# Zeroing R on the Scalar engine, class A of group 0 filled between the weight banks, one context-weight load, ten looked-up pairs

## The chip, the cores and the metric

The kernel runs on one core of a Trainium2 chip. The metric is the device time of one execution in microseconds, as a median over runs; lower is better. In the texts PE is the tensor engine, DVE the vector engine, ACT the scalar engine, POOL the GpSimd engine and SP the engine that only issues transfers here. A DMA is a transfer; it is issued by an engine and lands later.

## The reference, cut to what matters

A recommendation model: 26 embedding fields are looked up for 512 samples, two "CIN" layers combine them, and a three-layer tower gives one number per sample. In the reference's words, with the loops left out:

```python
e = stack([tbl_0[ids[:, 0]], ..., tbl_25[ids[:, 25]]], axis=1)       # 512 x 26 x 32
x1 = einsum('bik,bjk,hij->bhk', e,  e, W1) + b1[None, :, None]       # 128 x 26 x 26 weights
x2 = einsum('bik,bjk,hij->bhk', x1, e, W2) + b2[None, :, None]       # 128 x 128 x 26 weights
z = sum(concat([x1, x2], axis=1), axis=-1)                           # 512 x 256
h = concat([z, dense_ctx], axis=1)                                   # 512 x 272
h = maximum(h @ W_top1 + b_top1, 0)                                  # 512
h = maximum(h @ W_top2 + b_top2, 0)                                  # 256
y = h @ W_top3
```

All is float32. The tables have 1,000 to 125,000 rows of 32 numbers; eight of them have 1,000 rows.

## The kernel before, in words

Since the sum over the 32 embedding positions is taken at the end, both CIN layers reduce to products of fields summed over the positions, times weights that depend on W1 and W2 alone. The kernel has therefore two parts: a **preparation** that combines W1 and W2 into weight matrices (`v_in`, `v_ac`, `wg`), and a **stage for each of four groups** of 128 samples.

**Preparation.** PE multiplies W2 by W1 (26 "mix" banks of PSUM, line 657), ACT copies each bank out (883). DVE adds mirrored entries of the copies into `vh_in` and `vh_ac` (`mixed_terms` for the two halves of the fields, `own_terms`), and PE turns these into `v_ac` (4 banks) and `v_in` (8 banks) in twelve banks in turn: a partial sum with the unmixed weights (`v_unmixed`, 674 and 677), then matmuls against the identity that add the mixed ones (`v_mixed`, 690). Four PSUM banks serve as a ring: a bank is used again only when ACT has copied the one four turns before, and the unmixed part runs three banks ahead. A warm-up of twelve matmuls (635) fills the time between the last bank and group 0.

**Gathering.** Most fields are gathered by POOL, one indirect transfer for each field and group, in order of groups (358). For fields with a 1,000-row table some are looked up by PE instead, in pairs: `OH_PAIRS` lists (group, field, field). A look-up is a matmul of a one-hot matrix of row numbers by the table laid out as 125 rows of eight entries (739); DVE then picks one entry of eight by a mask and a sum (`pick`, 519 and 523). `OH_AT` says behind which block of a group's stage PE does the look-ups for the next group. SP loads the row numbers (`octet`) and the eight tables.

**A group's stage.** DVE transposes the embeddings in parts (`PARTS`: class A is fields 0 to 12, class B fields 13 to 23, and the last two), copies them into `l` as single columns (540) and writes the products of fields beside them (558, 562). `R` holds each sample's embeddings in a block pattern: it must be zero elsewhere and is filled once for each group, by ACT for groups 0 and 1 (`fill_r`, 901, four copies for each part) and by DVE for groups 2 and 3. PE multiplies `l` by `R` in twelve blocks (711, 712 for eight of them, done in pairs; 719, 720 for four), ACT copies each block out (918, 925). Then come `z` (755, 760, 748) and the three layers of the tower (786 to 790, 809, 820), which for one group run inside the next group's stage.

**Order.** Each engine's program is written out by hand; the engines meet at semaphores only. DVE zeroes `R` with one memset (608) ahead of everything that follows the first sums of W1. `split_wt1c` cuts the 16 weight rows of the context into three bfloat16 parts (597 to 606), from eight copies of these rows that SP loads one by one (322). ACT copies out all weight banks and then fills R for group 0 (950 to 953).

## Time and profile before

| | |
|---|---|
| median of 3 runs | 156.27 us (155.42 to 156.29) |
| profiled execution | 155.39 us, span 153.6 us |
| PE busy | 141.7 us, 92% of the span |
| DVE busy | 103.3 us, 67% |
| ACT busy | 70.6 us, 46% |
| POOL busy | 78.7 us, 51%, 77.9 of it 80 gathers |
| PE's share of the chain that ended last | 66% (DVE 22%, DMA 5%) |

The span is the time from the first to the last instruction in the trace; the execution's own time is 1.79 us longer. Busy shares average over stages that have different limits, so they are read together with the chain of waits. Line numbers are those of the kernel before.

### The profile page before, as it was taken

Reading aid. Unit: us, or ns where it says so; the run is one execution under the profiler, and the core shown is the slowest. Engines: PE = TensorE matmul, PEld = TensorE weight load, DVE = VectorE, ACT = ScalarE, POOL = GpSimd, SP = SyncE. Lnnn points to the kernel's source line nnn. Section 1 sums busy time; section 2 is a strip of 40 time slices with the busy share of each in tenths; the row PEclk is TensorE's granted clock in tenths of the full one; section 3 lists DMA queues with packets and bytes.
Section 4 is the critical chain, followed back from the end, with each engine's and each line's share of the span. In section 5 each row is a group of like instructions: output and inputs, shape, how many; then the busy total and the mean of one; then the engine's idle time right before and its main releaser. Section 6 shows DMA issues by size and latency. Waiting matters only on the chain.

```text
span 153.6 us, 5416 instructions
## 1 busy us (share of the span) xinstructions
PE 141.7 (92%) x2331; PEld 128.6 (84%) x2331; DVE 103.3 (67%) x339; ACT 70.6 (46%) x176; POOL 78.7 (51%) x88
## 2 busy tenths in 40 slices
PE   6999995899984999995899999999999999999994
PEld 6979953677874889995797999998999999899992
DVE  6868999999991069999326999944999994000000
ACT  1129950324396779019335920355660055690042
POOL 3777777877777777777777777773000000000000
PEclk9999999999999999999789999999999999999999
DMA  6986434951110142200001421110212000032000
GB/s 113 380 185 159 129 131 147 250 145 50 17 15 13 17 78 61 49 13 17 9 17 17 84 72 28 15 17 9 46 35 70 0 0 4 4 74 68 4 0 1
DMA packets 8810, 9.76 MB, mean 64 GB/s; under 512 B 2961, under 2 KB 7791, under 8 KB 8481
## 3 DMA queue, kind: packets, MB, share of 16 engines
q1 hardware_dynamic: 5678, 8.07, 17.7%
q0 software_dynamic: 2560, 1.32, 6.5%
q8 instruction: 18, 0.29, 0.8%
q10 hardware_dynamic: 548, 0.04, 0.2%
q14 instruction: 6, 0.05, 0.1%
HBM read 8.37 MB, written 1.04 MB: 61 GB/s over the span
## 4 chain that ended last, share of the span: by engine, by line
PE 66%; DVE 22%; DMA 5%; issue 4%; ACT 1%; SPq 1%; DVEq 0%
PE h2y L755 11%; PE ring L711 8%; PE ring L690 6%; PE h2y L760 6%; PE ring L739 5%; PE h2y L809 5%; DMA w<-in_L_rec_W 5%; DVE l L562 5%; PE ring L719 4%; PE ring L712 4%; PE ring L677 4%; DVE emb L523 2%; PE ring L720 2%; PE ring L635 2%; DVE r L608 2%
## 5 line engine op out<-in xcount | busy, mean ns | idle before, releaser
L358 POOL DMA_INDIRECT emb<-in_tbl,idx x80 | 77.9, 973 | 25.7 <-issue 24.1
L755 PE MATMUL h2y<-t_in,v_in 128*128 128x128 f32 x208 | 24.0, 275 | 0.0
L755 PEld LDWEIGHTS h2y<-t_in,v_in 128*128 128x128 f32 x208 | 23.8, 192 | 0.2
L711 PE MATMUL ring<-r,l 64*64 64x52 f32 x512 | 18.8, 224 | 4.8 <-issue 4.6
L711 PEld LDWEIGHTS ring<-r,l 64*64 64x64 f32 x512 | 17.0, 138 | 7.4 <-issue 6.5
L918 ACT COPY t_in<-ring 128x416 f32<-128x416 f32 x32 | 15.2, 529 | 13.2 <-PE ring L712 11.8
L519 DVE TENSOR_TENSOR ctx_x<-ring,mask 128x512 f32<-128x512 f32 x10 | 6.9, 686 | 18.4 <-PE ring L739 18.2
L712 PE MATMUL ring<-r,l 64*64 64x52 f32 x512 | 19.0, 224 | 0.3 <-issue 0.3
L712 PEld LDWEIGHTS ring<-r,l 64*64 64x64 f32 x512 | 17.0, 138 | 0.0
L562 DVE TENSOR_TENSOR l<-sg_b,l 128x192 f32<-128x192 f32 (+5 forms) x72 | 16.1, 298 | 0.1
L562 DVE TENSOR_TENSOR l<-sg_a,l 128x192 f32<-128x192 f32 (+5 forms) x72 | 15.7, 297 | 0.0
L933 ACT ACTIVATE z<-h2y,kb 128x128 f32<-128x128 f32 x4 | 1.5, 368 | 30.3 <-PE h2y L760 30.3
L720 PE MATMUL ring<-r,l 128*42 128x52 f32 x256 | 12.9, 209 | 0.1
L523 DVE TENSOR_REDUCE emb<-ctx_x 128x64 f32<-128x512 f32 x12 | 12.6, 1052 | 0.4
L719 PE MATMUL ring<-r,l 128*42 128x52 f32 x256 | 12.9, 209 | 0.0
L719 PEld LDWEIGHTS ring<-r,l 128*42 128x42 f32 x256 | 12.2, 117 | 0.5 <-issue 0.3
L720 PEld LDWEIGHTS ring<-r,l 128*42 128x42 f32 x256 | 12.2, 117 | 0.3 <-issue 0.3
L760 PE MATMUL h2y<-t_ac,v_ac 106*128 106x128 f32 x104 | 12.3, 275 | 0.0
L760 PEld LDWEIGHTS h2y<-t_ac,v_ac 106*128 106x128 f32 x104 | 11.9, 192 | 0.0
L739 PE MATMUL ring<-small_tbl,octet 125*128 125x256 f32 x40 | 10.8, 400 | 0.0
L901 ACT COPY r<-l 32x416 f32<-32x416 f32 (+2 forms) x24 | 10.5, 437 | 0.3
L657 PE MATMUL ring<-w1s,w2t 128*128 128x211 f32 x52 | 9.5, 343 | 0.0
(142 smaller groups left out, 240.2 us busy)
## 6 DMA issues: line engine op xcount, KB each, us to landing
w2t<-in_L_rec_W SPq DMA_DIRECT2D x1, 1664.0 KB, 7.2
emb<-in_tbl,idx POOLq DMA_INDIRECT x80, 2.5
octet<-in_octet_ids SPq DMA_DIRECT2D x1, 1250.0 KB
wt<-in_W_top SPq DMA_DIRECT2D x2, 512.0 KB, 8.8
small_tbl<-in_tbl SPq DMA_DIRECT2D x8, 125.0 KB
gram_scratch<-t_in SPq DMA_DIRECT2D x4, 169.0 KB
gram<-gram_scratch SPq DMA_DIRECT2D x4, 126.0 KB
w<-in_L_rec_W SPq DMA_DIRECT2D x1, 338.0 KB, 7.9
```

What stands on the lines that cost most here:

```text
L358: pool.indirect_dma_start(out=emb[:, g, f * K:(f + 1) * K], out_offset=None, in_=a[f"tbl_{f}"][:, :], in_offset=bass.IndirectOffsetOnAxis( ...
L523: dve.tensor_reduce(dst, masked.rearrange("p f a d -> p f d a"), AX.X, ALU.add).then_inc(picked_out, 1)
L562: last = dve.tensor_tensor(lc(c, col, n), sgt[c][:, :, q:q + n], lc(c, SGL + p, 1).to_broadcast([P, NT, n]), ALU.mult)
L711: pe.matmul(banks[h][0:HALF, s], l[r, t, 0:HALF], fields, start=True, stop=True)
L712: last = pe.matmul(banks[h][HALF:P, s], l[r, t, HALF:P], fields, start=True, stop=True)
L719: pe.matmul(ps[0:NX, s], l[:, t, P:P + NX], R[:, t, :, NH:NF], start=True, stop=True)
L720: last = pe.matmul(ps[HALF:HALF + NX, s], l[:, t, P + NX:LW], R[:, t, :, 0:NH], start=True, stop=True)
L739: last = pe.matmul(ps[:, i * OCT * K:(i + 1) * OCT * K], onehot[0:OR, n, i, :], small_tbl[0:OR, f, :], start=True, stop=True)
L755: last = pe.matmul(z2p, v_in[:, j, :], t_in[:, j, :], start=(start and j == 0), stop=(stop and j == NF - 1))
L760: last = pe.matmul(z2p, v_ac[0:MC, j, :], t_ac[0:MC, j, :], start=(start and j == 0), stop=(stop and j == NH - 1))
L901: last = act.copy(R[s, :, q, f0:f1], lc(c, SGL + o, w)[s, :, :])
L918: act.copy(t_in[:, :, :].rearrange("p j (t q) -> p j t q", q=4)[:, :, t0:t0 + BLK, 2 * h:2 * h + 2], ps[:, 0:BLK * 2 * NF].rearrange("p (t ...
```

## The change

- DVE's memset of R is gone; ACT copies a column of zeros (`zero`, made by DVE's first instruction) over R, right behind its six DMA issues.
- ACT fills class A of group 0 between the last `v_ac` bank and the first `v_in` bank, no longer behind all banks.
- The context's weight rows come as one load of 128 rows, repeated eight times by the host, not as eight loads of 16 rows.
- `split_wt1c` is cut in two: the first two instructions run ahead of `mixed_terms(0)`, the other four behind it.
- The pairs (2, 13, 17) and (3, 18, 22) are no longer looked up but gathered: ten pairs, not twelve. Group 1's first look-up comes behind block 5, not 7.

```diff
-OH_AT = ((7, 11, 11), (3, 5, 11), (3, 5, 11, 11))
+OH_AT = ((5, 11, 11), (3, 5), (3, 5, 11))
...
-            (2, 3, 5), (2, 8, 10), (2, 13, 17),
-            (3, 3, 5), (3, 8, 10), (3, 13, 17), (3, 18, 22))
+            (2, 3, 5), (2, 8, 10),
+            (3, 3, 5), (3, 8, 10), (3, 13, 17))
...
-            for s in range(SLOTS):
-                sp.dma_start(wt1c_in[s * CTX:(s + 1) * CTX, :], a["W_top1"][2 * P:2 * P + CTX, :]).then_inc(wt1c_loaded, 16)
+            sp.dma_start(wt1c_in[:, :], a["ctx_rows"]).then_inc(wt1c_loaded, 16)
...
+            dve.memset(zero[:, :], 0.0).then_inc(zero_made, 1)
             dve.memset(ctx_x[:, :, :, :], 0.0).then_inc(ctx_split, 1)
...
+            def split_wt1c_high():
+
+                dve.wait_ge(wt1c_loaded, 16)
                 dve.tensor_copy(wt1c[:, :], wt1c_in[:, :]).then_inc(wt1c_split, 1)
                 dve.wait_ge(wt1c_split, 1)
                 dve.tensor_tensor(wt1c_rest[0][low, :], wt1c_in[low, :], wt1c[low, :], ALU.subtract).then_inc(wt1c_split, 1)
+
+            def split_wt1c_low():
+
                 dve.wait_ge(wt1c_split, 2)
...
-            dve.memset(R[:, :, :, :], 0.0).then_inc(zeroed, 1)
             one_hot()
+            split_wt1c_high()
             mixed_terms(0)
-            split_wt1c()
+            split_wt1c_low()
             mixed_terms(1)
...
+            act.wait_ge(zero_made, 1)
+            act.copy(R[:, :, :, :], zero[:, :].unsqueeze(2).unsqueeze(3).to_broadcast([P, NT, 4, NF])).then_inc(zeroed, 1)
+
             def take_out(n):
...
             for n in range(EARLY, len(pre)):
+                if n == at[("v_in", 0, 4)]:
+                    fill_r(0, 0)
                 take_out(n)
-            for part in range(len(PARTS)):
-                fill_r(0, part)
+            fill_r(0, 1)
+            fill_r(0, 2)
...
+    inputs["ctx_rows"] = _np.tile(_np.asarray(inputs["W_top1"])[2 * P:2 * P + CTX], (SLOTS, 1))
```

How the instructions stand on the engines at the three places that matter. ACT before, from the last issue to group 0's first block (`r<-l` are fills of R, `v_ac<-ring` and `v_in<-ring` copies of weight banks):

```order
L868 DMA rows<-in_L_rec_b 1x128
L880 ACT_TABLE_LOAD
L880 CAST ctx_t<-ring 128x128 x4
...
L890 COPY v_ac<-ring 106x128
L890 COPY v_in<-ring 128x512 x3
L890 COPY v_in<-ring 128x128
L890 COPY v_in<-ring 128x512 x3
L890 COPY v_in<-ring 128x128
L901 COPY r<-l 32x32x13 x4
L901 COPY r<-l 32x32x11 x4
L901 COPY r<-l 32x32x2 x4
```

ACT now, the same stretch:

```order
L873 DMA rows<-in_L_rec_b 1x128
L876 ACT_TABLE_LOAD
L876 COPY r<-zero 128x3328
L888 CAST ctx_t<-ring 128x128 x4
...
L898 COPY v_ac<-ring 106x128
L909 COPY r<-l 32x32x13 x4
L898 COPY v_in<-ring 128x512 x3
...
L898 COPY v_in<-ring 128x128
L909 COPY r<-l 32x32x11 x4
L909 COPY r<-l 32x32x2 x4
```

The copy of zeros stands between the table load and the first bank, and four of the twelve fills have moved in front of the eight `v_in` banks.

DVE before, between the first sums of W1 (`w1g`) and the second set of mixed terms, with what each waits for:

```order
L418 COPY w1g<-w 128x169
L608 MEMSET r 128x3328
L490 CAST iota_pf<-iota_p 128x1 [waits iota_ready]
...
L500 TENSOR_TENSOR mask<-place,iota_af 128x192 [waits octet_step]
L436 COPY vh_in<-mix 128x13x13 [waits pre_out,octet_step]
...
L452 TENSOR_TENSOR vh_ac<-mix 128x42x13
L597 CAST wt1c<-t_in 128x512 [waits wt1c_loaded]
L599 TENSOR_TENSOR t_in<-t_in,wt1c 64x512 [waits wt1c_split]
L601 CAST wt1c<-t_in 32x512 [waits wt1c_split]
```

DVE now, the same stretch:

```order
L420 COPY w1g<-w 128x169
L492 CAST iota_pf<-iota_p 128x1 [waits iota_ready]
...
L502 TENSOR_TENSOR mask<-place,iota_af 128x160 [waits octet_step]
L599 CAST wt1c<-t_in 128x512 [waits wt1c_loaded,octet_step]
L601 TENSOR_TENSOR t_in<-t_in,wt1c 64x512 [waits wt1c_split]
L438 COPY vh_in<-mix 128x13x13 [waits pre_out]
...
L454 TENSOR_TENSOR vh_ac<-mix 128x42x13
L606 CAST wt1c<-t_in 32x512 [waits wt1c_split]
```

The memset is gone, and the cast that waits for the context weights' load stands ahead of the first mixed terms.

PE in group 0's stage before, around group 1's first look-up (`ring<-small_tbl,octet`):

```order
L712 MATMUL ring<-r,l 64x52
L739 MATMUL ring<-small_tbl,octet 128x256 [waits t_out,small_a_in,onehot_ready]
L739 MATMUL ring<-small_tbl,octet 128x256
L719 MATMUL ring<-r,l 42x52 [waits t_out,pairs]
L720 MATMUL ring<-r,l 42x52
```

PE now, at the same look-up:

```order
L717 MATMUL ring<-r,l 64x52
L744 MATMUL ring<-small_tbl,octet 128x256 [waits t_out,small_a_in,onehot_ready]
L744 MATMUL ring<-small_tbl,octet 128x256
L716 MATMUL ring<-r,l 64x52 [waits t_out]
L717 MATMUL ring<-r,l 64x52
```

The look-up stood behind all eight blocks of the first kind and ahead of the four of the second; now it stands behind six of the eight.

## Rows read from the trace of the kernel before

**Rows 1.** Chain of waits in order of time: start us, us, what.

```profile
13.84 2.83 DVE r L608
...
43.01 2.94 PE ring L635 x24
45.96 2.40 issue
...
53.31 1.07 PE ring L739 x4
```

**Rows 2.** Timeline of ACT: start us, us, instruction [idle before <-releaser].

```profile
9.46 0.78 ACT L880 CAST ctx_t<-ring 128x128 bf16<-128x128 f32 x4 [4.86 <-PE ring L649]
...
11.77 8.77 ACT L883 COPY mix<-ring 128x211 f32<-128x211 f32 x25
...
32.74 0.27 ACT L890 COPY v_ac<-ring 106x128 f32<-106x128 f32 x1 [0.49 <-PE ring L690]
34.49 0.59 ACT L890 COPY v_in<-ring 128x512 f32<-128x512 f32 x1 [1.49 <-PE ring L690]
...
42.85 5.41 ACT L901 COPY r<-l 32x416 f32<-32x416 f32 x12
...
59.43 2.26 ACT L901 COPY r<-l 32x416 f32<-32x416 f32 x4
...
72.39 1.03 ACT L901 COPY r<-l 32x64 f32<-32x64 f32 x4
```

**Rows 3.** Windows: length, PE, PEld, DVE, ACT, POOL busy, granted clock, DMA, GB/s.

```profile
73.53:100.11 26.58, 26.58 (x526) 24.87 (x530) 19.76 (x49) 10.05 (x23) 20.34 (x21) 0.94 0.18 35
100.11:127.18 27.07, 27.06 (x538) 25.20 (x540) 22.22 (x57) 11.32 (x27) 3.90 (x5) 1.00 0.12 25
...
73.53:78.35 4.82, 4.82 (x137) 4.44 (x137) 0.91 (x1) 0.93 (x2) 3.76 (x4) 0.65 0.08 14
100.11:103.36 3.25, 3.25 (x137) 3.02 (x137) 1.44 (x6) 1.57 (x4) 2.33 (x4) 1.00 0.09 15
```

**Rows 4.** Timeline of PE: second look-up, first v_ac bank, a partial sum, group 1's start.

```profile
24.22 1.03 PE L739 MATMUL h2y<-small_tbl,octet 125*128 125x256 f32 x4
27.36 1.12 PE L690 MATMUL ring<-ident,vh_ac 128*106 128x128 f32 x8 [2.11 <-DVE vh_ac L452]
...
35.41 1.02 PE L677 MATMUL ring<-w2t,w1c 128*128 128x512 f32 x2
...
73.53 0.23 PE L711 MATMUL ring<-r,l 64*64 64x52 f32 x1 [2.24 <-issue]
```

**Rows 5.** Timeline of DVE: mask, split, single columns, group 1's pick, group 2's.

```profile
18.21 0.36 DVE L500 TENSOR_TENSOR mask<-place,iota_af 128x192 f32<-128x192 f32 x1
...
21.02 0.42 DVE L597 CAST wt1c<-t_in 128x512 bf16<-128x512 f32 x1
...
30.52 0.59 DVE L540 COPY l<-sg_a 128x416 f32<-128x416 f32 x1
...
54.40 0.69 DVE L519 TENSOR_TENSOR ctx_x<-ring,mask 128x512 f32<-128x512 f32 x1 [7.79 <-PE ring L739]
...
91.85 0.68 DVE L519 TENSOR_TENSOR ctx_x<-ring,mask 128x512 f32<-128x512 f32 x1
...
93.71 0.56 DVE L535 STREAM_TRANSPOSE sg_b<-emb 128x352 f32<-128x352 f32 x1
```

**Rows 6.** SP's eight issues (timeline); landing of the first, and of the last two.

```profile
8.74 4.70 SPq L322 DMA_DIRECT2D t_in<-in_W_top  x8
...
DMA to landing us min/median/max: 3.3/3.3/3.3
...
DMA to landing us min/median/max: 5.0/5.5/5.9
```

**Rows 7.** POOL: gather 61, counted from 0 (timeline), and the landing of all 80.

```profile
81.81 0.95 POOL L358 DMA_INDIRECT emb<-in_tbl,idx  x1 [0.30 <-issue]
...
DMA to landing us min/median/max: 2.3/2.5/5.2
```

More of the change, by code:

```diff
@@ L109, in build @@
         sample_of = sb("sample_of", [P, 4])
+        zero = sb("zero", [P, 1])
         idx = sb("idx", [P, G, NF], I32)
@@ L194, in build @@
         w1x_copied = sem("w1x_copied")
+        zero_made = sem("zero_made")
         zeroed = sem("zeroed")
@@ L590, in build_b @@
                 products(1, across).then_inc(pairs, 1)
-            def split_wt1c():
-                mid, lo = slice(P // 2, 3 * P // 4), slice(3 * P // 4, P)
-                low = slice(P // 2, P)
-                dve.wait_ge(wt1c_loaded, 16 * SLOTS)
+            mid, lo, low = slice(P // 2, 3 * P // 4), slice(3 * P // 4, P), slice(P // 2, P)
+            def split_wt1c_high():
+                dve.wait_ge(wt1c_loaded, 16)
                 dve.tensor_copy(wt1c[:, :], wt1c_in[:, :]).then_inc(wt1c_split, 1)
@@ L987 @@
 _INS = (["dense_ctx", "ids"] + [f"tbl_{f}" for f in range(NF)]
-        + ["W_top1", "b_top1", "W_top2", "b_top2", "W_top3", "L0_rec_W1", "L0_rec_b1", "L0_rec_W2", "L0_rec_b2", "octet_ids", "place_ids"])
+        + ["W_top1", "b_top1", "W_top2", "b_top2", "W_top3", "L0_rec_W1", "L0_rec_b1", "L0_rec_W2", "L0_rec_b2", "octet_ids", "place_ids", "ctx_rows"])
 def kernel(**inputs):
```

## The prediction

> **What bounds the kernel now.** I read the page's busy shares first and set them aside: PE's 92% is an average over stages. The chain of waits in order of time shows two regimes. Up to 48.36 us PE is not the bound: the chain runs through DVE, whose 2.83 us memset of R stands in it, then through the weight banks, and ends in a gap of 2.40 us behind the warm-up matmuls; group 0's first transposing matmul starts at its end, at 48.36 [rows 1]. ACT's timeline names the gap: its twelve fills of R run from 42.85 for 5.41 us, to 48.26, and PE starts 0.10 behind them [rows 2]. From 73.53 on PE has no idle left: 26.58 busy of 26.58 us in group 1's stage, 27.06 of 27.07 in group 2's [rows 3]. Between the two lies one more gap, 2.24 us ahead of 73.53 [rows 4]; there too ACT is last, with the fill that starts at 72.39 and ends at 73.42 [rows 2]. So time is to be had before 48.36 by shortening what DVE and ACT do, and after 73.53 only by taking work from PE.
>
> **The change, part by part.**
>
> *The memset leaves DVE.* DVE runs without a gap worth the name from the memset at 13.84 to the end of the second set of mixed terms at 27.31, for which PE sits idle 2.11 us, until 27.36 [rows 1, 4]. Without the memset that end is 27.31 - 2.83 = 24.48. PE itself is busy with the second look-up until 24.22 + 1.03 = 25.25 [rows 4]; I take 25.20 as its start, since neighbouring matmuls overlap a little. Gain at PE: 27.36 - 25.20 = 2.16; DVE keeps 0.72 us in hand.
>
> *ACT zeroes R instead.* No row shows a copy of 3,328 elements per partition. From below: a copy of 512 elements takes 0.59 us and one of 128 takes 0.27 [rows 2], so 0.32 per 384 elements, 2.9 us in all. From above: one fill of R, 2.26 / 4 = 0.57 us for 416 elements, gives 4.5. ACT is idle for 4.86 us, from 4.60 (the end of its table load) to 9.46 [rows 2], so even 4.5 ends at 9.1: it costs nothing. Without that cover it would be 2.9 to 4.5 on the path to the first mix bank. The memset of one column on DVE, less than 0.1 us, lies ahead of DVE's wait for a weight load: nothing.
>
> *One load, and the split in two halves.* The split's first two instructions, from 21.02 to 22.17, now precede the first mixed terms. The sum on DVE is the same, but the load is wanted at 18.57 - 2.83 = 15.74, behind the mask, and not at 21.02 [rows 5]. The eight loads were issued from 8.74 on over 4.70 us; the first landed 3.3 us after its issue, at 12.0, the last two 5.0 to 5.9 after theirs, at up to 13.04 + 5.9 = 18.9 [rows 6]. Eight loads would thus be late for the new place. The one load is issued at 8.74 and carries the bytes of all eight: from below it lands as the first did, 12.0; from above as the last did, 18.9. It stands in the queue where the first stood, so I take that row and add 2 us for seven times its bytes: 14, in time by 1.7, cost nothing. The first mixed terms also want ACT's thirteenth mix copy, at 11.77 + 12 x 0.351 = 16.0 [rows 2]; DVE comes to them at 16.9. The Trainium skill, DMA: Bandwidth & Descriptors, section "Rules for kernel authors", says that many small transfers should be made one and that those under 64 KB are mostly overhead. By it the one load would land near 12 and the sum would be the same. SP's loads behind it are issued some 4 us earlier; their first users come past 40 us: nothing.
>
> *Class A's fill goes between the banks.* ACT's last v_ac copy ends at 33.01, now at 33.01 - 2.16 = 30.85. DVE's single columns of class A are there at 31.11 - 2.83 = 28.28 [rows 5], so the fill starts at once, takes 2.26, ends at 33.11, and the first v_in copy (0.59) ends at 33.70. PE wants that bank free for the partial sum that began at 35.41, now 33.25 [rows 2, 4]: a stall of 0.45, where the copy had been done 0.33 before. The banks then end 2.16 - 0.45 = 1.71 earlier, and the fills left behind them take 5.41 - 2.26 = 3.15. Group 0 starts at 42.85 - 1.71 + 3.15 + 0.10 = 44.39: gain 3.97. Late next are the warm-up matmuls, which end at 45.95 - 1.71 = 44.24 [rows 1], 0.15 before it, so hardly more could be had.
>
> *Group 1's first look-up one pair of blocks earlier.* DVE waits for it 7.79 us [rows 5]. It moves from 4.95 us behind the start of group 0 (53.31 less 48.36) to about 3.5 behind it, and DVE's whole work for group 1 moves with it. But group 1's start hangs on ACT's fills, which stand behind the z copies, and those follow PE through group 0 [rows 2]. So this is worth nothing beyond the 3.97, and the 2.24 us gap stays. Its cost: the tenth block now waits for the pick to free its bank. A pick takes 93.71 - 91.85 = 1.86 us with its gaps; in between PE does two blocks of one kind and one of the other, some 1.9. Nothing, if by little.
>
> *Ten pairs, not twelve.* One look-up less in group 1's stage and one less in group 2's, each 1.06 us of PE [rows 1], where PE has no idle: 2.12. DVE loses the pick of 1.86 with each [rows 5], more than PE loses, so it stays ahead of PE. POOL gathers four columns more, 1.25 us apiece. Group 2's class B then ends with gather 61 (counted from 0), which starts at 81.81 and lands 2.5 us later, at 84.3 [rows 7]; DVE wants it at 93.71 - 3.97 - 1.86 = 87.9. From there to group 3's class B POOL needs 20 x 1.25 = 25.0 us, PE's stage 27.07 - 1.06 = 26.0. Hidden by 3.6 and 4.6 us; without that cover each would cost its lateness in full.
>
> **Sum:** 3.97 + 2.12 = 6.09. The profiled execution took 155.39 us with a span of 153.6: it becomes 149.3. It lies 0.88 below the median of 156.27; taken off the median the sum gives 150.2. I say 149.7.
>
> **Rivals.**
>
> *The slow stretch behind the gap goes away.* From 73.53 to the first look-up the stage takes 4.82 us at a granted clock of 0.65, part of it at 1.2 GHz; the same instructions of group 2 take 3.25 at 1.00 [rows 3]: 1.57 us. Before the fall PE had been idle 2.24 us. But idle stretches of 2.11 and 2.40 us, ahead of 27.36 and 48.36, were followed by no fall, so it hangs on more than the gap. Missed, the time is 149.3 - 1.57 = 147.7; met once more, 150.9. For missing it: all that precedes moves by 4 us. Against: the gap stays. The Trainium skill, TensorE: Matmul & The Clock Gate, section "What's actually happening", says that the lower clock is the default, that activity releases it, and that the moment varies from run to run. By it either outcome is open.
>
> *The load lands late.* At 18.9 DVE waits 3.2 us, PE all of it but its 0.72: 2.4, so 151.7. For it: the last two of the eight. Against: they were issued 4 us later, beside the next loads. The Trainium skill, DMA: Bandwidth & Descriptors, section "Why a DMA increments its semaphore by 16 and not by 1", says that a load counts as landed once the last of its engines is done, and that the row count decides how many engines it has. By it tables of 125 rows crowd a few engines, and a load of 128 rows behind them waits for the fullest; the first small load's 3.3 us [rows 6] does not show that.
>
> *Slower than before, by the same wait.* The new wait stands where the memset stood. It eats the whole gain from a landing at 15.74 + 0.72 + 6.09 = 22.5 on, 13.8 us after issue, against 5.9 for the slowest of the eight. It would have to be held up by the 1 MB of one-hot rows issued next; at 24 it gives 149.3 + 24 - 16.46 = 156.8.
>
> *The change doesn't do what it says:* ACT's fill blocks the banks instead of using idle time if DVE's columns come after 30.85. They would have to be 2.6 us late, which is the late load again.
>
> **Chances.** Forecast 0.62 (148.7 to 150.9, with either base and a stall of 0.3 to 0.6); slow stretch missed 0.17; load late 0.12; a second fall or a new stall up to 154, 0.06; slower 0.03. The range that leaves 2 in 10 out is 147.3 to 151.9. A change below 1% can't be told from none here. Faster by over 1% (under 154.7) 0.93, within it 0.04, slower 0.03.
>
> **What would show it.** In the new trace: R's copy on ACT ends before 9.2 and the first ctx_t copy stays at 9.5; the split's first cast follows the mask at 15.8 without idle; PE's first v_ac bank at 25.2; four fills between the v_ac and v_in copies; group 0's start at 44.4 with next to no gap, group 1's at 69.6 behind a gap of 2.2; stages of 25.5 and 26.0 us for groups 1 and 2. Wrong if the cast waits for the load, if a pick or a transpose waits for a gather, if group 1's start is not held by ACT, or if the granted clock falls elsewhere than behind that gap.

## The result, and the profile of the changed kernel

The changed kernel takes 150.78 us (median of 4 executions, 149.72 to 151.76), the kernel before 156.28 beside it (155.42 to 157.88): a ratio of 0.9665, 95% interval 0.9555 to 0.9774. It is faster, and the time lies 1.1 us above the forecast of 149.7. The four times stand in two pairs: 149.72 and 150.00 at a granted clock of 1.000, 151.57 and 151.76 at 0.988 and 0.989. The profiled execution is one of the second pair: 151.57 us, span 149.7, so 3.82 and 3.9 less than the profiled execution of before. Each of these two profiled executions holds one slow stretch behind the gap ahead of group 1, so they can be compared place by place.

The page's busy rows, the clock's and the transfers' in 40 slices of 3.74 us:

```profile
PE 140.4 (94%) x2323; PEld 127.4 (85%) x2323; DVE 96.6 (65%) x335; ACT 73.5 (49%) x177; POOL 83.0 (55%) x92
...
PEclk9999999999999999999599999999999999999999
...
GB/s 120 376 188 176 143 142 215 208 78 15 18 13 18 17 84 81 20 13 13 13 18 18 86 75 25 13 18 18 59 51 66 0 0 4 7 74 71 3 0 1
```

PE gave up 1.3 us of work (141.7 before). The clock row has one low slice, at 71 to 75 us.

The chain of waits in order of time (start, duration, what), with the steps up to group 0 and the gap ahead of group 1:

```profile
8.63 8.41 DMA t_in<-in_ctx_rows
17.14 0.44 DVE wt1c L599
...
26.25 1.12 PE ring L695 x8
...
69.03 2.25 issue
```

The memset of [rows 1] is gone from the chain. In its place stands a transfer, the context weights' one load, 8.41 us long. DVE's timeline (start, duration, instruction, idle before it and what ended that) shows the wait:

```profile
14.70 0.33 DVE L502 TENSOR_TENSOR mask<-place,iota_af 128x160 f32<-128x160 f32 x1
17.14 0.43 DVE L599 CAST wt1c<-t_in 128x512 bf16<-128x512 f32 x1 [2.11 <-DMA t_in<-in_ctx_rows]
```

DVE was ready at 15.03 and stood idle for 2.11. In [rows 5] the mask came at 18.21; it is here 3.51 earlier, 2.83 for the memset and the rest for an idle 0.64 ahead of the memset that went with it. PE's timeline at the first v_ac bank and at the starts of groups 0 and 1 answers [rows 4]:

```profile
26.25 0.36 PE L695 MATMUL ring<-ident,vh_ac 128*106 128x128 f32 x1 [1.17 <-DVE vh_ac L454]
...
45.62 0.23 PE L716 MATMUL ring<-r,l 64*64 64x52 f32 x1 [0.27 <-issue]
...
71.28 0.31 PE L716 MATMUL ring<-r,l 64*64 64x52 f32 x1 [2.25 <-issue]
```

ACT's timeline, to be read beside [rows 2]: the copy of zeros, the fill between the banks, what is left behind them, and the fills ahead of group 1.

```profile
4.55 2.96 ACT L876 COPY r<-zero 128x3328 f32<-128x3328 f32 x1
9.42 0.77 ACT L888 CAST ctx_t<-ring 128x128 bf16<-128x128 f32 x4 [1.91 <-PE ring L654]
...
31.80 2.24 ACT L909 COPY r<-l 32x416 f32<-32x416 f32 x4
34.06 1.07 ACT L898 COPY v_in<-ring 128x512 f32<-128x512 f32 x2
...
42.38 3.14 ACT L909 COPY r<-l 32x352 f32<-32x352 f32 x8
...
67.06 2.05 ACT L909 COPY r<-l 32x352 f32<-32x352 f32 x4
...
70.15 1.03 ACT L909 COPY r<-l 32x64 f32<-32x64 f32 x4
```

The stages, as windows (length, then PE, PEld, DVE, ACT and POOL busy with their counts, granted clock, DMA share, GB/s); the first is group 0's, the second and third answer the first two of [rows 3], the last two the other two:

```profile
45.62:71.28 25.66, 22.85 (x503) 21.56 (x503) 18.35 (x52) 14.50 (x34) 19.56 (x21) 1.00 0.17 36
71.28:96.97 25.69, 25.69 (x522) 24.18 (x525) 18.12 (x50) 10.05 (x23) 19.54 (x21) 0.94 0.18 36
96.97:123.20 26.23, 26.22 (x535) 24.46 (x537) 20.48 (x55) 11.34 (x27) 10.41 (x11) 1.00 0.14 30
71.28:76.06 4.78, 4.78 (x137) 4.50 (x137) 0.00 (x0) 0.92 (x2) 3.56 (x5) 0.66 0.08 14
96.97:100.22 3.25, 3.25 (x138) 3.02 (x137) 0.42 (x2) 1.57 (x4) 2.39 (x3) 1.00 0.09 18
```

Where the 3.9 us came from, by place:

| place | before | changed | gain | forecast |
|---|---|---|---|---|
| first v_ac bank on PE | 27.36 | 26.25 | 1.11 | 2.16 |
| from there to the warm-up | 15.65 | 16.16 | -0.51 | -0.45 |
| gap behind the warm-up | 2.40 | 0.27 | 2.13 | 2.26 |
| group 0's stage | 25.17 | 25.66 | -0.49 | 0 |
| group 1's stage | 26.58 | 25.69 | 0.89 | 1.06 |
| group 2's stage | 27.07 | 26.23 | 0.84 | 1.06 |
| the rest | 26.42 | 26.50 | -0.08 | 0 |

### The profile page after: what moved, and what is told of

Its sections match the earlier page's. It is cut to its first block, busy times and chain, and to the rows that moved or that the text cites. A ratio compares the mean times of both kernels' runs of the same rounds, so it can differ in the third digit from the quotient of the medians.

```text
span 149.7 us, 5391 instructions
## 1 busy us (share of the span) xinstructions
PE 140.4 (94%) x2323; PEld 127.4 (85%) x2323; DVE 96.6 (65%) x335; ACT 73.5 (49%) x177; POOL 83.0 (55%) x92
## 4 chain that ended last, share of the span: by engine, by line
PE 75%; DVE 6%; DMA 6%; SPq 5%; ACT 3%; issue 3%; DVEq 0%; ACTq 0%
PE h2y L760 16%; PE ring L716 8%; PE h2y L765 8%; PE ring L724 6%; DMA t_in<-in_ctx_rows 6%; PE ring L744 6%; PE h2y L814 5%; PE ring L695 5%; SPq L320 4%; PE ring L717 3%; PE ring L682 3%; PE ring L725 3%; PE ring L753 2%; PE ring L640 2%; DVE vh_in L454 2%
## 5 line engine op out<-in xcount | busy, mean ns | idle before, releaser
L359 POOL DMA_INDIRECT emb<-in_tbl,idx x84 | 82.1, 978 | 26.9 <-issue 25.3
L716 PE MATMUL ring<-r,l 64*64 64x52 f32 x512 | 19.2, 226 | 3.0 <-issue 2.8
L716 PEld LDWEIGHTS ring<-r,l 64*64 64x64 f32 x512 | 17.3, 140 | 5.4 <-issue 3.9
L717 PE MATMUL ring<-r,l 64*64 64x52 f32 x512 | 19.2, 226 | 0.0
L521 DVE TENSOR_TENSOR ctx_x<-ring,mask 128x512 f32<-128x512 f32 x8 | 5.5, 688 | 19.0 <-PE ring L744 18.9
L717 PEld LDWEIGHTS ring<-r,l 64*64 64x64 f32 x512 | 17.3, 140 | 0.0
L725 PE MATMUL ring<-r,l 128*42 128x52 f32 x256 | 13.2, 209 | 0.4 <-issue 0.3
L724 PE MATMUL ring<-r,l 128*42 128x52 f32 x256 | 13.2, 209 | 0.0
L525 DVE TENSOR_REDUCE emb<-ctx_x 128x64 f32<-128x512 f32 x10 | 10.5, 1053 | 0.3
L640 PE MATMUL h1p<-ident 128*128 128x128 f32 x48 | 8.2, 346 | 1.5 <-POOL ident L349 1.5
```

What stands on the lines that cost most here:

```text
L359: pool.indirect_dma_start(out=emb[:, g, f * K:(f + 1) * K], out_offset=None, in_=a[f"tbl_{f}"][:, :], in_offset=bass.IndirectOffsetOnAxis( ...
L525: dve.tensor_reduce(dst, masked.rearrange("p f a d -> p f d a"), AX.X, ALU.add).then_inc(picked_out, 1)
L640: pe.matmul(bank[:, 0:P], ident[:, :], ident[:, :], start=True, stop=True)
L716: pe.matmul(banks[h][0:HALF, s], l[r, t, 0:HALF], fields, start=True, stop=True)
L717: last = pe.matmul(banks[h][HALF:P, s], l[r, t, HALF:P], fields, start=True, stop=True)
L724: pe.matmul(ps[0:NX, s], l[:, t, P:P + NX], R[:, t, :, NH:NF], start=True, stop=True)
```

## The experiments

Time and ratio of each are against the kernel before on the same chip (medians there 156.02, 158.04 and 156.04 us for the three sets), not against the changed kernel; stages and waits are from one profiled execution each. Six kernels have two executions only (the zeroing alone, the memset back, 128 rows, the fill behind, twelve pairs, the look-up back). For five of these, all but 128 rows, the interval of the ratio reaches above 0.98, so their times show that they are faster than before but not that they are so by 2%; what they are used for is the place of a wait in the trace. Where a kernel's stage has the slow stretch of [rows 3] in it, the text says so: it alone is worth 1.5 us.

### Zeroing R by ACT alone

The kernel before with `zero` and ACT's copy in place of the memset, and nothing else:

```diff
+            act.wait_ge(zero_made, 1)
+            act.copy(R[:, :, :, :], zero[:, :]...to_broadcast([P, NT, 4, NF])).then_inc(zeroed, 1)
...
-            dve.memset(R[:, :, :, :], 0.0).then_inc(zeroed, 1)
```

> The kernel before with one edit: ACT copies the zeros over R, DVE's memset is gone. Eight loads, the split in one piece behind the first mixed terms, twelve pairs, all fills behind the banks. Theory (the eight loads, the last of which landed near 18.9, bind DVE at the split once it comes 2.8 us earlier): DVE reaches the split at 17.3 to 18.2 and waits 0.7 to 1.6 us; PE's first v bank starts at 25.2 to 25.5 and not at 27.36, group 0 at 46.3 and not 48.36, span 2.0 shorter than before's. Rival (the wait for the loads eats it): v bank later than 26.5, span less than 1 shorter.

Measured: 153.80 us, ratio 0.9739 (0.9563 to 0.9915). DVE's timeline at the first mixed terms, and PE's at the first v_ac bank and group 0's start:

```profile
15.91 0.32 DVE L439 COPY vh_in<-mix 128x169 f32<-128x169 f32 x1 [1.60 <-ACT mix L888]
...
25.24 0.36 PE L692 MATMUL ring<-ident,vh_ac 128*106 128x128 f32 x1
...
46.24 0.23 PE L713 MATMUL ring<-r,l 64*64 64x52 f32 x1 [2.40 <-issue]
```

The bank starts 2.12 earlier than before, right behind the look-up and without idle, and group 0 too (48.36 to 46.24). So the term of 2.16 was right for the zeroing by itself. The wait that was expected at the split did not come: DVE reached the split at 18.57 and went on at once. It waited earlier, 1.60 us ahead of the first mixed terms, for ACT's mix copy, which the prediction had put at 16.0; that wait ends at 15.91. In the full change the same bank starts at 26.25: what else the change does ahead of it costs 1.01 us, by one execution of each. The slow stretch stands behind the 2.40 us ahead of group 0 in this execution, not in group 1's stage.

### The memset back on DVE

The changed kernel with the memset back in front of `one_hot()` and ACT's copy of zeros taken out:

```diff
-            act.copy(R[:, :, :, :], zero[:, :]...to_broadcast([P, NT, 4, NF])).then_inc(zeroed, 1)
...
+            dve.memset(R[:, :, :, :], 0.0).then_inc(zeroed, 1)
             one_hot()
```

> The changed kernel with R zeroed by DVE again, ahead of the one-hot rows, and no copy of zeros on ACT; the one load and the split in halves stay. Theory (the late load had taken the memset's place): the load landed at 17.0 in the changed kernel, so a memset of 2.83 us ahead of the mask ends most of the wait; the cast starts at about 18.5, not 17.14, without idle, PE's first v bank at 27.6, group 0 at 47.0: 1.4 us later than the changed kernel, not 2.8. Rival (the memset costs its full 2.83): group 0 at 48.4.

Measured: 153.26 us, ratio 0.9705 (0.9600 to 0.9810). The cast of the context weights follows the mask without idle, at 17.98, since by then the load has landed. PE:

```profile
27.26 1.12 PE L696 MATMUL ring<-ident,vh_ac 128*106 128x128 f32 x8 [2.22 <-DVE vh_ac L454]
...
48.32 0.23 PE L717 MATMUL ring<-r,l 64*64 64x52 f32 x1 [0.27 <-issue]
```

The bank is 1.01 later than in the changed kernel, not 2.1: beside the late load the zeroing is worth only half of its price. Group 0's start is 2.70 later, because here the clock fell among the banks: behind PE's idle 2.22 us the matmuls of the next banks ran slower (the page's clock slices from 26.5 to 34.1 us are at 0.8 and 0.7), and 27.26 to 45.11 took 17.85 us where the changed kernel takes 16.16. Group 1's start met no fall in this execution.

### The load ahead of the tables

The changed kernel with the one load issued before the four small tables, not behind them:

```diff
+            sp.dma_start(wt1c_in[:, :], a["ctx_rows"]).then_inc(wt1c_loaded, 16)
             load_tables(OH_B, small_b_in)
-            sp.dma_start(wt1c_in[:, :], a["ctx_rows"]).then_inc(wt1c_loaded, 16)
```

> The changed kernel with one edit: SP issues the context weights' load ahead of the four small tables, not behind them. Theory (the load is late because of what is queued ahead of it): in the changed kernel it was issued at 8.63 us and landed 8.4 us later, and DVE's cast waited 2.11 us for it. Issued at about 3.1 it should land by 12, DVE should pass from the mask to the cast at 15.0 without idle, end the second mixed terms 2.1 us earlier (24.0), and PE should start its v banks at 25.1, where its second look-up ends, 1.15 earlier than the 26.25 of the changed kernel. Group 0's first block: 45.62 - 1.15 = 44.5. Span 1.1 us shorter than the changed kernel's in an execution with the same clock. Rival 1 (the transfer is slow wherever it stands, for instance beside the gathers): the cast still waits 1 us or more. Rival 2 (the tables become the late ones): PE's first look-up waits for them, and the v banks start no earlier than 26.2.

Measured: 150.09 us, ratio 0.9649 (0.9558 to 0.9741). SP's timeline and DVE's:

```profile
3.38 0.50 SPq L322 DMA_DIRECT2D t_in<-in_ctx_rows  x1
3.92 5.22 SPq L320 DMA_DIRECT2D small_tbl<-in_tbl  x4
...
14.97 0.33 DVE L502 TENSOR_TENSOR mask<-place,iota_af 128x160 f32<-128x160 f32 x1
15.33 0.52 DVE L599 CAST wt1c<-t_in 128x512 bf16<-128x512 f32 x1
```

The load still needs 8.8 us, but from 3.38 on, and DVE no longer waits for it. The weights of W1, in flight at the same time, land half a microsecond later, so DVE starts on them at 10.14 and not at 9.61: part of the gain goes there, and the first v_ac bank starts at 25.45, not at the 25.1 expected. Group 0 starts at 44.74, 0.88 earlier than in the changed kernel. Note the 8.8 us: here no table stood ahead of the load, only the loads of W2 and W1, which were still in flight, and the tables came right behind it. So the time from issue to landing is not owed to the tables ahead alone; the early landing, at 12.1, is owed to the early issue.

### 128 rows in place of 125

The changed kernel with the small tables and the one-hot rows padded to 128 rows, the order of the loads kept:

```diff
-                    sp.dma_start(small_tbl[0:OR, i, :], ...)
+                    sp.dma_start(small_tbl[:, i, :], ...)
...
-            sp.dma_start(octet[0:OR, OH_FIRST:NP, :, :], ...)
+            sp.dma_start(octet[:, OH_FIRST:NP, :, :], ...)
```

> The changed kernel with the order of the loads kept, but the small tables and the one-hot rows loaded as 128 rows (padded by the host) where they had 125; PE still reads 125. Theory (transfers of 125 rows are slow because they use few of the 16 DMA engines, and the context load waits behind them on those): the cast waits under 0.3 us instead of 2.11, the load lands within 4 us of its issue and not 8.4, SP's four table issues take less than the 5.45 us they took, and the DMA share between 13 and 26 us rises in rate from some 140 GB/s. Group 0 starts at 44.5. Rival (it is the bytes ahead in the queue, or the gathers beside it): the landing stays at 8 us after issue, group 0 at 45.6. The Trainium skill, DMA: Bandwidth & Descriptors, section 'Why a DMA increments its semaphore by 16 and not by 1', says that the number of engines is the largest divisor of the row count up to sixteen, by which 125 rows would be an estimate of five engines.

Measured: 148.88 us (2 executions), ratio 0.9559 (0.9472 to 0.9646). SP's timeline of the changed kernel:

```profile
3.14 5.45 SPq L320 DMA_DIRECT2D small_tbl<-in_tbl  x4
8.63 1.44 SPq L323 DMA_DIRECT2D t_in<-in_ctx_rows  x1
...
10.81 11.28 SPq L320 DMA_DIRECT2D small_tbl<-in_tbl  x4
```

And of this kernel, with its DVE rows, its first v_ac bank on PE and the page's transfer row (slices of 3.68 us):

```profile
3.50 2.27 SPq L320 DMA_DIRECT2D small_tbl<-in_tbl  x4
5.81 0.48 SPq L323 DMA_DIRECT2D t_in<-in_ctx_rows  x1
...
6.82 1.97 SPq L320 DMA_DIRECT2D small_tbl<-in_tbl  x4
...
14.22 0.33 DVE L502 TENSOR_TENSOR mask<-place,iota_af 128x160 f32<-128x160 f32 x1
14.58 0.43 DVE L599 CAST wt1c<-t_in 128x512 bf16<-128x512 f32 x1
...
24.80 0.93 PE L695 MATMUL ring<-ident,vh_ac 128*106 128x128 f32 x7
```

```profile
GB/s 96 388 376 407 361 19 13 13 15 12 19 12 18 18 90 78 20 18 12 17 12 52 53 85 16 13 18 18 76 37 70 0 0 4 50 34 73 0 0 1
```

The same bytes, 2.4% more with the padding: four tables are issued in 2.27 us and not 5.45, the other four in 1.97 and not 11.28, and from 3.7 to 18.4 us the transfer row shows 361 to 407 GB/s, where the changed kernel's shows 142 to 188 from 7.5 to 22.5 us. This trace gives no landing time for the load, issued at 5.81; in the two later kernels with the same loads (below) it was issued at 5.55 and 5.63 and landed 6.2 and 6.4 us later, at 11.7 and 12.1, not within the 4 us expected. DVE goes from the mask to the cast without idle, the first v_ac bank starts at 24.80, and group 0 at 44.09, 1.53 earlier than in the changed kernel. The time is 1.0 us below the changed kernel's two executions at the same clock (149.72 and 150.00). So it was the 125-row transfers that made the load late: they held up its issue by 2.8 us (8.63 against 5.81) and its landing by some 2.1 more (8.4 against 6.2 and 6.4). The Trainium skill, DMA: Bandwidth & Descriptors, section "Why a DMA increments its semaphore by 16 and not by 1", says that the number of DMA engines a transfer uses is the largest number up to 16 that divides its row count: by it, as an estimate, 125 rows use 5 and 128 rows use all 16. The rates here agree in kind (a factor of 1.9 to 2.9, for a mix of transfers); which engines worked is shown by no row.

### The fill behind the banks

The changed kernel with class A's fill back behind all banks:

```diff
-                if n == at[("v_in", 0, 4)]:
-                    fill_r(0, 0)
                 take_out(n)
+            fill_r(0, 0)
             fill_r(0, 1)
```

> The changed kernel with class A's fill of group 0 back behind all weight banks. Theory (the fill costs its 2.24 us where it stands behind the banks, and 0.24 as a stall between them): PE's banks run without the 0.24 us stall, the twelve fills take 5.4 us behind them, group 0 starts at 45.62 - 0.24 + 2.25 = 47.6, with 2.3 us of PE idle behind the warm-up. Rival (the copies of the banks were late for other reasons, and the fill between them delays them all): start below 47.

Measured: 153.61 us, ratio 0.9727 (0.9573 to 0.9880). PE's timeline:

```profile
41.79 2.94 PE L640 MATMUL ring<-ident 128*128 128x128 f32 x24 [0.62 <-ACT v_in L898]
47.13 0.23 PE L716 MATMUL ring<-r,l 64*64 64x52 f32 x1 [2.40 <-issue]
```

From the first v_ac bank (26.13 here) to the warm-up it takes 15.66, the changed kernel 16.16: the fill costs 0.50 in the banks, twice the 0.24 of PE's idle time that the expectation took for it. The gap of 2.40 is back. The fill between the banks is worth 1.51 us at group 0's start (45.62 against 47.13), not the 2.0 expected. In this execution the clock fell behind both gaps: windows of 4.77 us from 47.13 at 0.64 and from 73.33 at 0.66.

### Twelve pairs

The changed kernel with the two pairs back:

```diff
-OH_AT = ((5, 11, 11), (3, 5), (3, 5, 11))
+OH_AT = ((5, 11, 11), (3, 5, 11), (3, 5, 11, 11))
-            (2, 3, 5), (2, 8, 10),
-            (3, 3, 5), (3, 8, 10), (3, 13, 17))
+            (2, 3, 5), (2, 8, 10), (2, 13, 17),
+            (3, 3, 5), (3, 8, 10), (3, 13, 17), (3, 18, 22))
```

> The changed kernel with the two removed pairs back, (2,13,17) and (3,18,22), looked up behind block 11 as before; everything else as changed. Theory (each look-up costs its 1.06 us of PE, which has no idle in these stages): group 1's stage 25.69 + 1.06 = 26.75 us, group 2's 26.23 + 1.06 = 27.29, group 0's start and stage unchanged, span 2.1 longer than a changed execution at the same clock (151.8 with the slow stretch, 150.2 without). Rival (the price is what the stages lost between the two profiled executions, 0.89 and 0.84, the rest being covered): span 1.7 longer. Rival 2 (the gathers were near the path, so that fewer of them give something back): under 1.5.

Measured: 153.19 us, ratio 0.9701 (0.9521 to 0.9880). Windows of groups 1 and 2:

```profile
71.90:98.90 27.00, 26.83 (x526) 24.98 (x527) 19.27 (x50) 10.00 (x23) 20.57 (x22) 0.94 0.19 35
98.90:125.98 27.08, 27.07 (x539) 25.21 (x539) 21.75 (x55) 11.32 (x27) 4.90 (x6) 1.00 0.12 26
```

Group 1's stage, with a slow stretch in it as in the changed kernel, is 1.31 longer there, 0.17 of it a pause; PE's busy time is 1.14 longer. Group 2's stage is 0.85 longer. Together the two pairs are worth 2.0 to 2.2 us against the changed kernel's own stages, which is what two look-ups of 1.06 cost. But that price is not firm. In the kernels with the zeroing alone (twelve pairs) and with the memset back (ten), whose group 1 stages both have no slow stretch, the stage takes 25.02 and 24.19, a difference of 0.83. And group 2's stage, 27.08 with twelve pairs in all three traces, takes 26.2 to 26.3 in some kernels with ten and 26.5 to 26.8 in others, for no reason that the traces show. So a look-up less is worth 0.5 to 1.1 us, and the expectation's two prices, 2.1 and 1.7 for both, can't be told apart.

### The first look-up back behind block 7

```diff
-OH_AT = ((5, 11, 11), (3, 5), (3, 5, 11))
+OH_AT = ((7, 11, 11), (3, 5), (3, 5, 11))
```

> The changed kernel with group 1's first look-up put back behind group 0's block 7 (it stands behind block 5 in the change); all else kept. The prediction priced this move at nothing, and the stage from group 0's start to group 1's start came out 0.49 us longer in the changed kernel (25.66 against 25.17 before). Theory (the move is worth nothing, the 0.49 are small waits for VectorE's copies and the extra ScalarE work): group 1 starts 25.4 to 25.8 us behind group 0's start, time 149.6 to 151.8 as the changed kernel. Rival (the early look-up splits a run of transposes and pays a switch and a pause, the 0.27 and 0.30 us seen at 48.14 and 54.13): the stage falls back to 25.2, time some 0.4 lower in executions with the same granted clock.

Measured: 152.01 us (2 executions: 151.0 at clock 1.000, 153.03 at 0.989), ratio 0.9739 (0.9621 to 0.9857). Windows of groups 0 and 1:

```profile
45.59:71.68 26.09, 22.89 (x502) 21.63 (x503) 18.28 (x52) 14.54 (x34) 20.00 (x21) 1.00 0.18 36
71.68:95.84 24.16, 24.16 (x518) 22.69 (x519) 18.16 (x51) 10.08 (x23) 18.12 (x20) 1.00 0.19 37
```

Group 0's stage is not shorter with the look-up back: 26.09, outside the 25.4 to 25.8 that the theory gave and against the 25.2 of the rival. It holds pauses on PE of 0.27 and 0.68 us, the second put down to nothing the trace shows. Less its pauses it is 25.14; the changed kernel's is 25.66 less 0.27 and 0.30, so 25.09; with the load first it is 25.11 with no pause at all. Before it was 25.17 less a pause of 0.30, so 24.87. The rival falls: the early look-up is not what lengthened the stage. About 0.25 of the 0.49 are pauses that come and go with the execution; some 0.2 stay unexplained.

### Closing the gap ahead of group 1

The changed kernel with group 1's class B fill ahead of the copies of z, and its last fill ahead of the ReLUs:

```diff
+            fill_r(1, 1)
             z_copy(0, (1, 0))
 
             def group(g):
                 if g in R_ACT:
-                    fill_r(g, 1)
+                    fill_r(g, 2)
                 relu1(g - 1)
-                if g in R_ACT:
-                    fill_r(g, 2)
```

> The changed kernel with one edit on ACT: class B's fill of R for group 1 runs ahead of group 0's z copies, in ACT's idle time, and the fill of the last two fields ahead of the first layer's four ReLUs, not behind them. Theory (group 1's start hangs on ACT's fills, not on DVE): PE's last layer-1 matmul ended at 69.03 and group 1 started at 71.28; the fills now end near 68.3, so group 1 starts at about 69.1, held by PE, 2.2 us earlier. Theory on the clock (the slow stretch needs this gap): without the gap the granted clock stays at 1.00, the stretch from the start to the first look-up takes 3.25 and not 4.78 us, and the span falls by 2.2 + 1.5 = 3.7 us against the profiled execution of the changed kernel (149.7), to 146.0. Rival on the clock (the stretch comes whether PE pauses or not): the start moves by 2.2 but the 4.8 us stay, span 147.5. Rival on the start (DVE's products bound it, they ended at 68.1): start at or above 70.

Measured: 147.94 us (147.81 to 148.76, all four at clock 1.00), ratio 0.9516 (0.9444 to 0.9588). ACT's timeline, and windows from group 1's start:

```profile
63.15 2.06 ACT L909 COPY r<-l 32x352 f32<-32x352 f32 x4 [4.46 <-DVE l L542]
...
66.89 1.03 ACT L909 COPY r<-l 32x64 f32<-32x64 f32 x4
```

```profile
68.87:72.12 3.25, 3.25 (x138) 3.01 (x137) 0.83 (x1) 1.58 (x4) 2.34 (x4) 1.00 0.10 15
```

ACT does class B's fill in time in which it stood idle, and layer 1 of group 0 runs straight into group 1, at 68.87. The gap was ACT's order of work, nothing more. With the gap the slow stretch is gone too.

### Is it the idle time that brings the slow stretch?

The changed kernel with nine warm-up products on PE in the gap; everything else, the wait included, is kept:

```diff
                     layer1(g - 1)
+                    if g == 1:
+                        keep_warm(9, bank_of("t", TB), bank_free("t", TB))
```

> The changed kernel with nine warm-up products (results unused, 2.2 us by the 2.94 us of the twelve ahead of group 0) put on TensorE right behind layer 1 of group 0, where it stands idle for 2.25 us. The wait for ScalarE's fills stays, so group 1 can't start earlier than now. Theory (the slow stretch behind the gap, 4.78 us for what takes 3.3, comes of the idle time): group 1 starts at 71.2 to 71.5 as now, its first stretch takes 3.2 to 3.4 in every execution, the granted clock is 1.00 in all four, time 149.7 to 150.1 each, no second cluster at 151.6. Rival 1 (the clock falls for another reason): clock 0.989 in about half of the executions as in the changed kernel, time up to 151.8. Rival 2 (the warm-ups hold up group 1): the start moves by up to 0.5 and the time with it.

Measured: 150.45 us (149.33 to 151.57, all four at clock 1.00), ratio 0.9641 (0.9546 to 0.9736). PE's timeline and the window of the stretch:

```profile
68.85 2.17 PE L640 MATMUL ring<-ident 128*128 128x128 f32 x18
71.25 0.23 PE L716 MATMUL ring<-r,l 64*64 64x52 f32 x1 [0.23 <-issue]
```

```profile
71.25:74.50 3.25, 3.25 (x136) 3.02 (x136) 0.00 (x0) 0.95 (x2) 2.52 (x3) 1.00 0.12 20
```

Group 1 starts where it did, and its first stretch takes 3.25 us and not 4.78. That a fall needs idle time of PE holds over all executions: of 20 executions of kernels that keep the idle 2.25 us (the changed one, and those with the load first, 128 rows, twelve pairs, the fill behind, the memset back, the zeroing alone and the look-up back) 12 have a mean clock of 0.989 or less, from a fall here or behind another idle stretch of over 2 us; of 20 of kernels with no such stretch (this one, and the four with the gap closed) none is below 0.999. The kernel before has three such idle stretches (2.11, 2.40 and 2.24 us), and none of its 17 executions measured beside the runs reached more than 0.989. Of the 15 that enter the ratios, 10 show 0.988 or 0.989, which is one fall as in the profiled execution, and 5 show 0.977 or 0.978, which is two, as in the trace with the fill behind. So in these runs a fall came only with such idle time, but the idle time doesn't always bring one. The Trainium skill, TensorE: Matmul & The Clock Gate, section "What's actually happening", says that the moment of such a change varies from run to run, and the two pairs of the changed kernel, the same code with a fall and without, are in line with that. The time itself was not as expected: none of the four executions lies in the 149.7 to 150.1, they spread over 2.2 us at clock 1.00, up to 151.57, and the profiled one has a pause of 0.85 us at 129.44 that the trace gives no reason for. So the clock parts the changed kernel's two pairs, but a spread of that size is there without it, and the median is hardly below the changed kernel's.

### What bounds it once the gap is closed

The two mends together (the load first, the gap closed):

> Both edits in one kernel: the context load ahead of the tables, and the gap ahead of group 1 closed on ACT. If the two act at separate places, their gains add: 1.1 + 3.7 = 4.8 us below the changed kernel's profiled execution, span 144.9 (146.4 if the slow stretch stays). If DVE becomes the bound of group 1's start once everything ahead moves, the sum is smaller than the parts by the wait that shows ahead of group 1's first block.

Measured: 147.90 us, ratio 0.9505 (0.9430 to 0.9580): no less than with the gap closed alone. DVE's timeline, the rows that wait for gathers:

```profile
86.40 0.56 DVE L537 STREAM_TRANSPOSE sg_b<-emb 128x352 f32<-128x352 f32 x1 [2.22 <-DMA emb<-in_tbl,idx]
...
112.22 0.56 DVE L537 STREAM_TRANSPOSE sg_b<-emb 128x352 f32<-128x352 f32 x1 [1.13 <-DMA emb<-in_tbl,idx]
```

And PE's at group 2's start:

```profile
92.50 0.23 PE L716 MATMUL ring<-r,l 64*64 64x52 f32 x1 [0.51 <-DVE l L564]
```

Group 1 starts at 67.22, right behind layer 1 of group 0. Group 2 starts at 92.50, and there PE waits 0.51 us for DVE, which had waited for the gather. With the gap closed alone DVE's waits are 1.25 and 0.35, and PE doesn't wait. POOL issues one gather in 1.28 us, from 3.3 us to the last, in every one of these kernels. Of the 1.0 us by which the span of 145.9 misses the 144.9 of added gains, the gathers thus account for 0.51; a pause of 0.64 at 127.17 that is put down to nothing is as large.

128 rows and the closed gap, ten pairs:

> The changed kernel with the two mends that did not depend on each other: the small tables and their one-hot rows loaded as 128 rows, not 125 (group 0 started at 44.09 with it), and the class B fill of group 1 ahead of the z copies, the last fill ahead of the ReLUs (which took away the 2.25 us gap ahead of group 1). Ten pairs as in the change. Theory (GpSimd's gathers are the next bound, 84 of them, since they start no earlier): group 1 starts at 67.4, VectorE waits for gathers in groups 1 and 2 as in the kernel with both earlier mends (2.2 and 1.1 us there), group 2 starts at 92.5, span 145.5 to 146.1, time 147.3 to 148.0, granted clock 1.00 in all executions. Rival (TensorE remains the bound): the gains add, span 147.1 - 2.25 = 144.9, time 146.7.

Measured: 147.94 us (147.06 to 148.35), ratio 0.9459 (0.9389 to 0.9529). DVE waits 1.70 and 0.62 us for gathers. Group 1's start, at 68.11, carries a pause of 0.96 us of unknown cause, at 53.28 in group 0's stage; group 2 starts at 92.83, and PE waits 0.48 us for DVE there. The gains do not add to a median of 146.7, though the fastest execution, 147.06, comes near. The span of 146.5 is above the theory's 146.1. The gathers are thus shown to hold up group 2 by about 0.5 us; they are not shown to be what bounds the time, since the pauses take more.

The same with the pair (2, 13, 17) back, eleven pairs and 82 gathers:

```diff
-OH_AT = ((5, 11, 11), (3, 5), (3, 5, 11))
+OH_AT = ((5, 11, 11), (3, 5, 11), (3, 5, 11))
-            (2, 3, 5), (2, 8, 10),
+            (2, 3, 5), (2, 8, 10), (2, 13, 17),
```

> As the kernel with 128 rows and the closed gap, with one of the two removed pairs (2, 13, 17) back: 11 pairs, 82 gathers and not 84. Theory (gathers bound the ten-pair kernel): two gathers fewer land group 2's last ones about 2.5 us earlier, VectorE's waits for them vanish or fall below 0.5, and TensorE pays one look-up more (0.89 us by the stages of the changed kernel); group 2 starts at 92.3 to 92.6, group 3 at 117.6 to 118.6, span 145.0 to 146.0, time 146.8 to 147.8, so 0 to 0.8 less than with ten pairs. Rival (TensorE is the bound there): it is 0.9 slower than with ten pairs.

Measured: 147.85 us (147.23 to 148.66), ratio 0.9459 (0.9385 to 0.9534). DVE's transposes no longer wait for a gather, as expected, and group 2 starts at 92.51, inside the 92.3 to 92.6. But group 3 starts at 119.51, not at 118.6 or before, and the time is that of ten pairs. Neither the theory's gain nor the rival's loss of 0.9 shows. That PE's extra look-up took what the gathers gave would fit, but isn't shown: a pause of 0.54 stands in group 2's stage here, one of 0.96 in group 0's with ten pairs.

Four kernels thus lie at 147.9 us. No execution of theirs, 147.06 to 148.76, is as slow as the fastest of the changed kernel, 149.72. Closing the gap is the smallest edit that gets there; what the load and the look-ups add to it is below what these runs can tell.

## Why the prediction was right or wrong

**What bounds the kernel: right but for one thing.** PE's start of group 0 moved with DVE and ACT, and in the stages of groups 1 and 2 work taken from PE gave time. But that was not the only way to gain time there: the slow stretch inside group 1's stage, 1.5 us in which PE counts as busy, went away wherever the idle time ahead of it was filled or closed.

**The memset: right by itself, not in the sum.** 2.12 alone, against 2.16. In the full change PE gained 1.11.

**One load, taken as landing at 14 and costing nothing: wrong, and the step that failed.** It landed at 17.04, inside the bounds of 12.0 and 18.9, and DVE waited 2.11 us; "wrong if the cast waits for the load" was the prediction's own sign. I had taken the first of the eight loads as the nearest row, and added 2 us for the bytes. But a load of 128 rows is not the first of 16 rows with more bytes: it took 8.41 us from issue to landing. The run with 128-row tables ahead of it shows that the 125-row tables cost it some 5 us, in a later issue and a slower landing. The run with the load first shows that even with no table ahead it takes 8.8. The rival "the load lands late" is what happened, at a smaller price than its 2.4: PE itself stood idle 1.17 us of the 2.11, so DVE had 0.94 in hand at PE's first bank (0.72 by the prediction; part of the idle 0.64 that vanished with the memset may be the rest). The run with the zeroing alone puts PE's loss at 1.01; the run with 128 rows gets 1.45 back, 0.15 of it from weights of W1 that landed earlier there. I had given that rival 0.12, and held against the crowding the 3.3 us of the first small load [rows 6]; that figure did not carry over to a load of 128 rows, which took 8.41. The Trainium skill, DMA: Bandwidth & Descriptors, in the section named beside that rival, ties a load's landing to the last of its engines; the landings here are in line with it, though no row shows single engines, and the rule deserved more than 0.12.

**ACT's zeroing: right.** 2.96 us against 2.9 from below, over at 7.51, and the first context cast stays at 9.42 [rows 2].

**Class A's fill between the banks: right in mechanism, near in size.** A stall of 0.51 for 0.45, and the gap 2.13 shorter for 2.26. At the end ACT's fills are still last, as forecast: they end at 45.52, 0.17 behind the warm-up, where the forecast had 0.15.

**The first look-up earlier, worth nothing: right as to the look-up.** That nothing else would lengthen group 0's stage was wrong by 0.49; half of it are pauses that come and go, the other half stays open. The 2.25 us gap ahead of group 1 stayed as forecast, for the reason given: ACT's last fill ends at 71.18 and PE starts at 71.28.

**Two pairs fewer: right in mechanism, a little large.** 0.89 and 0.84 for 1.06 each between the two profiled executions, 1.14 and 0.85 of PE time against the kernel with twelve pairs. No gather was waited for. The cover was smaller than thought for group 2: gather 61 was issued at 82.21 in the changed kernel and landed 4.2 us later, at 86.4, not 2.5 later, so it was there 3.2 us before DVE wanted it at 89.57 and not 3.6; in the run with the gap closed DVE waited for it until 86.95. The pace was 1.28 us a gather, not 1.25, so the 20 gathers to group 3's take 25.6 and not 25.0.

**The sum.** By rows it gave 6.1 from one profiled execution to the next; 3.9 came. Short are the late load (1.0), group 0's stage (0.5), the look-ups (0.4), and the gap, the stall and the end of the program (0.3). The forecast of 149.7 still lies near the median of 150.78, for a reason that is not to its credit: half of the executions miss the slow stretch, which the sum had kept, and the median lies between the pairs. In those the time is 149.72 and 150.00. The executions with the stretch, which is what the sum of 149.3 was made for, took 151.6, 2.3 more than it. They lie where the rival with the late load put them, at 151.7, but by luck as well: the load cost 1.0 of its 2.4, and other terms the rest.

**The rival of the missed stretch** was given 0.17. It happened in two of four. The argument against it, that idle stretches of 2.11 and 2.40 were followed by no fall, was true of one profiled execution and of nothing else: the runs above show falls behind both of these places, too. That points to a gain which the prediction didn't price. The change shortens these two idle stretches, from 2.11 to 1.17 and from 2.40 to 0.27, and leaves one of over 2 us where there were three. By the clocks above the kernel before falls 1.3 times in an execution and the changed one 0.5 times. At 1.5 us a fall that is, as an estimate, 1.2 us, and it goes most of the way from the 3.9 us between the two profiled executions to the 5.5 us between the medians.

## What to carry to other kernels

A wait that a change adds has to be priced from the transfers that stand ahead of it in the queue, their shape included, not from the transfer it replaces; a load that is wanted early is issued early. A row count of 125 in the tables that ride in front made a load behind them land some 5 us later. Where one engine's idle time ends in a gap on another, first look whether its own order of work makes the gap, and after each gain ask which engine runs at a fixed pace: here the gathers, at 1.28 us apiece, came to hold PE up by 0.5 us. Two mends that gave 0.7 and 2.8 us of the median alone gave 2.9 together.

## What the runs showed of the hardware

- From 7.5 to 22.5 us, with tables of 125 rows in flight, the core moved 142 to 188 GB/s; with the same tables in 128 rows it moved 361 to 407, from 3.7 to 18.4. Issuing the eight took SP 16.7 us in place of 4.2.
- An idle 2.2 to 2.4 us of PE was followed by a stretch at the lower of its two clock levels (1.2 GHz; means of 0.64 to 0.66 over 4.8 us) in 12 of 20 executions of kernels that keep such idle time ahead of group 1, and in all 17 of the kernel before that were measured beside them, which has three such places; it came at three different places of the program. With matmuls of no use in the same 2.2 us it did not come in 4 of 4, and with the gap closed not in 16 of 16.
- PE made pauses of 0.13 to 0.96 us that are put down to nothing in the trace. They are not spread evenly: in 12 of the 14 profiled kernels one of 0.13 to 0.85 us stands among group 3's last four blocks, 7.6 to 8.6 us behind that group's start, and in 8 one of 0.19 to 0.96 at the like place of group 0, where the kernel waits for no semaphore. Their cause is open; differences below 1 us between two single executions mean little here.
